# Two expert numbers loaded in every TensorE turn instead of five in every fourth, and row numbers four at a time in SyncE

## The chip, the cores and the metric

The kernel runs on one core of one Trainium2 chip. The metric is the device time of one execution in microseconds (us), lower is better. A core has five engines with instruction streams of their own: TensorE (PE in the profile; PEld is its weight load), VectorE (DVE), ScalarE (ACT), GpSimd (POOL) and SyncE (SP), which issues transfers. They meet through semaphores. A letter q behind an engine's name (PEldq, SPq) stands for an instruction that the engine's own sequencer executes: a wait, a branch, register arithmetic, or a load of numbers from on-chip memory into registers (TENSOR_LOAD).

## The reference

The input is `x` of shape (32, 256, 128): 8192 tokens of width 128. Four sublayers follow each other, and each adds `_layernorm(f(_layernorm(x)))` to `x`: a mixing of positions by a softmax over sines of mean head vectors, three chained projections with tanh, a causal attention whose scores are the product of two rotary dot products, and a mixture of 32 experts. The change is in the last one:

```python
x = hidden_states.reshape(-1, h)
shared_out = _swiglu(x, shared_gate_w, shared_up_w, shared_down_w)
logits = x @ gate_w
topk_ids = jnp.argmax(logits, axis=-1)
scores = jax.nn.sigmoid(jnp.max(logits, axis=-1))[:, None]
order = jnp.argsort(topk_ids)
sorted_x = (x * scores)[order]
g = _grouped_mm(sorted_x, routed_gate_w, tokens_per_expert)
u = _grouped_mm(sorted_x, routed_up_w, tokens_per_expert)
d = _grouped_mm(jax.nn.silu(g) * u, routed_down_w, tokens_per_expert)
return (shared_out + d[jnp.argsort(order)]).reshape(b, s, h)
```

Each token goes to one expert, and which one is known only when the kernel runs.

## The kernel before

The kernel is a sequence of phases, each with one instruction stream per engine written out by hand. `phase_route` computes the logits, scatters each token's row into the memory tensor `expert_rows`, sorted by expert and padded so that every expert begins a tile of 128 rows, and writes a small integer array `tables` in on-chip memory. Its cells 0 to 127 hold, for each tile, the first row in `expert_rows`; cells 128 (`P`) to 255 hold, for each tile, the number of its expert.

`phase_experts` then works through `NT` = 8192/128 + 32 = 96 tiles. All 32 experts' weights lie in on-chip memory (`w13` for gate and up, `w2` for down). The work of a tile is a pipeline of stages spread over turns: in turn t ScalarE scales tile t (`SCALE` = 0), TensorE transposes tile t - 1 (`ROWS_T`), computes gate and up of tile t - 2 (`GATE_UP`), transposes the hidden values of tile t - 4 (`HIDDEN_T`) and multiplies those of tile t - 5 with the down weights (`DOWN`); VectorE adds, measures and sums, GpSimd raises to a power and stores rows by an indirect transfer in turn t - 12 (`STORE`). `turns` writes out the first 16 turns, then makes a loop whose body is 16 turns (`SLOTS`), 5 passes here, and then writes out the rest, to turn 107. Within a turn TensorE's order is: down matmuls into `res_ps` (four of 128 columns in the trace, L1299), transpose into `xsT_ps` (L1307), two transposes into `hidT_ps` (L1313), gate and up into `gu_ps` (L1319). Each has its own wait ahead of it.

TensorE addresses the weights with registers that hold expert numbers, `down_expert` and `gate_expert`. `load_values` (L74, its load is recorded on L76) makes one load instruction for the cells that it is given. Before, TensorE loads five cells every fourth turn (`NUMBERS` = 4, and `DOWN - GATE_UP` = 3 less 2 more cells, so that one window serves both stages), at the head of the turn, ahead of the wait for `hidT_sb`. In the same phase SyncE loads 16 row numbers a pass and then issues 16 transfers of a tile of rows into `taken` (L1270), each of which from tile 16 on waits until a store has left its buffer (`stored`, by `wait_apart`, L71). In `phase_route` ScalarE loads eight numbers and eight, and SyncE eight, eight and one, by the same `load_values` (`write_tails`).

Of the kernel before, what the change touches and what calls it, by code (L numbers as in the profile page):

```python
# [20 lines left out]
P = 128  # L21
# [10 lines left out]
def turns(engine, turn, units, skew, per_pass=2, load=None, apart=2):  # L32

    def run(t, n, lo, hi, loaded):
        if load is None:
            turn(t, n % per_pass, lo, hi)
        else:  # L40
            turn(t, n % per_pass, lo, hi, loaded)

    first = -(-(skew + apart) // per_pass) * per_pass
    last = units - (units - first) % per_pass
    for t in range(first):
        run(t, t, 0, min(t, skew), (0, load(t, 1)) if load else None)
    with engine.Fori(0, (last - first) // per_pass, 1) as passes:
        loaded = load(passes * per_pass + first, per_pass) if load else None
        for n in range(per_pass):
            run(passes * per_pass + (first + n), n, 0, skew, (n, loaded))  # L50
    for t in range(last, units + skew):
        run(t, t, max(0, t - units + 1), skew, (0, load(t, 1)) if load else None)


def at(value):

    return not isinstance(value, int) or value > 0


def wait(engine, sem, value):  # L60

    if at(value):
        engine.wait_ge(sem, value)


def wait_apart(engine, sem, value, passed):


    if at(value):
        engine.wait_ge(sem, value)  # L70
        engine.sem_inc(passed, 1)  # L71


def load_values(nc, engine, cells, largest):  # L74

    _, values = nc.values_load_multi_w_load_instructions(  # L76
        cells, engines=[engine], min_val=0, max_val=largest,
        skip_runtime_bounds_check_because="the tables are made on the chip from counts and clipped to their range")
    return values
# [456 lines left out]
SLOTS = STRIP // DK  # L536
# [239 lines left out]
NE = 32  # L776
# [444 lines left out]
def phase_experts(nc, io, ident, minus_half, passed, weights, rows, tables):  # L1221
# [3 lines left out]
    with ctx:  # L1225
# [9 lines left out]
        SLOTS, STORES, HELD, NUMBERS = 16, 8, 8, 4  # L1235
# [25 lines left out]
        SCALE, ROWS_T, GATE_UP, HIDDEN_T, DOWN, BOTH, NORM, SUM, STORE = 0, 1, 2, 4, 5, 6, 10, 11, 12  # L1261
# [3 lines left out]
        @block.sync  # L1265
        def _(sp):
            def load(t, slot, first_row):
                if at(t - slot):
                    wait_apart(sp, stored[slot % STORES], (t - slot) * (16 // STORES) - (0 if slot >= STORES else 16), passed)
                sp.dma_start(taken[:, slot, :], rows[bass.ds(first_row, P), :]).then_inc(taken_in[slot], 16)  # L1270

            def rows_of(t, n):
                return load_values(nc, mybir.EngineType.SP, tables[0:1, bass.ds(t, n)], NROWS)

            for n, row in enumerate(rows_of(0, SLOTS)):
                load(n, n, row)
            with sp.Fori(1, NT // SLOTS, 1) as pass_of:
                for n, row in enumerate(rows_of(pass_of * SLOTS, SLOTS)):
                    load(pass_of * SLOTS + n, n, row)

        @block.tensor
        def _(pe):
            pe.wait_ge(weights_in, 4 * NU * 16)

            experts = []

            def turn(t, slot, lo, hi):
                par = slot % 2
                q = (par + 1) % 2
                n = slot % NUMBERS  # L1290
                if n == 0:
                    experts[:] = load_values(nc, mybir.EngineType.PE, tables[0:1, bass.ds(t + (P - DOWN), NUMBERS + DOWN - GATE_UP)], NE - 1)
                down_expert, gate_expert = experts[n], experts[n + DOWN - GATE_UP]
                if lo <= DOWN <= hi:
                    u = t - DOWN
                    pe.wait_ge(hidT_sb, u + 1)
                    wait(pe, both_done, u - 1)
                    for i in range(2):
                        last = pe.matmul(res_ps[q][:, :], lhsT=hidT[:, q, i * P:(i + 1) * P],  # L1299
                                         rhs=w2[:, :, :, :].rearrange("p e i f -> p (e i f)")[:, bass.ds(down_expert * (2 * D) + i * D, D)],  # L1300
                                         start=(i == 0), stop=(i == 1))
                    last.then_inc(res_done, 1)
                if lo <= ROWS_T <= hi:
                    u = t - ROWS_T
                    pe.wait_ge(scaled_done, u + 1)
                    wait(pe, xsT_sb, u)
                    pe.transpose(xsT_ps[:, :], scaled[:, q, :], ident[:, :]).then_inc(xsT_done, 1)  # L1307
                if lo <= HIDDEN_T <= hi:
                    u = t - HIDDEN_T
                    pe.wait_ge(hid_done, u + 1)  # L1310
                    wait(pe, hidT_sb, u - 1)
                    for i in range(2):
                        last = pe.transpose(hidT_ps[par][:, i * P:(i + 1) * P], hid[:, par, i * P:(i + 1) * P], ident[:, :])  # L1313
                    last.then_inc(hidT_done, 1)
                if lo <= GATE_UP <= hi:
                    u = t - GATE_UP
                    pe.wait_ge(xsT_sb, u + 1)
                    wait(pe, hid_done, u - 1)
                    pe.matmul(gu_ps[par][:, :, :].rearrange("p g i -> p (g i)"), lhsT=xsT[:, par, :],  # L1319
                              rhs=w13[:, :, :, :].rearrange("p e g i -> p (e g i)")[:, bass.ds(gate_expert * (2 * I), 2 * I)],  # L1320
                              start=True, stop=True).then_inc(gu_done, 1)
            turns(pe, turn, NT, SKEW, SLOTS)

        @block.vector
# [161 lines left out]
```

## Time and profile before

| | us |
|---|---|
| median of 3 runs | 1147.88 |
| lowest and highest | 1145.26, 1150.26 |
| profiled execution | 1150.5 |
| its span, first to last instruction | 1148.8 |
| TensorE busy in the span | 878.1 (76%) |
| GpSimd busy | 764.4 (67%) |
| VectorE busy | 733.5 (64%) |
| ScalarE busy | 617.1 (54%) |

The span is what the profiler recorded of one execution; the execution's own time stands 1.7 us above it. Instructions that a sequencer executes by itself, loads of numbers into registers among them, are not counted as busy. An engine that waits for nothing that the profile shows has its idle time put down to "issue".

### The profile page before, as it was taken

The numbers are of one execution on the slowest core, as the hardware profiler recorded it, in microseconds if no ns is written. First come the engines' busy times: TensorE is split into PE (matmuls) and PEld (weight loads), VectorE is DVE, ScalarE is ACT, GpSimd is POOL, SyncE is SP. The second block draws the span as 40 slices with busy tenths as digits, with TensorE's granted clock in tenths as the row PEclk, the third lists the DMA queues.
The fourth block names the chain that finished last, engine by engine and source line by source line (L and its number), as shares of the span: only waits on it lengthen the run. The fifth ranks groups of instructions, "written<-read, shape, count | busy, mean of one in ns | idle before, by whom it ended". The sixth has DMA issues, their size and how long they took to land. (4 is left out here: it accounts for less than half of the span.)

```text
span 1148.8 us, 25930 instructions
## 1 busy us (share of the span) xinstructions
PE 878.1 (76%) x6851; PEld 562.7 (49%) x6852; DVE 733.5 (64%) x2383; ACT 617.1 (54%) x1434; POOL 764.4 (67%) x1075
## 2 busy tenths in 40 slices
PE   4576675479999999999999864988881588878881
PEld 1254453346666666666666533665551344444440
DVE  5347888536777777777777743687852266666662
ACT  6524554315666666666666632666650366666661
POOL 6357777657778888878888734577773056666665
PEclk9668877558999999999999955999996799999995
DMA  5000000033444444444444418455117422222220
GB/s 155 27 3 1 0 0 1 0 109 92 136 133 134 127 119 134 135 135 124 119 124 135 130 28 256 153 168 166 56 61 173 105 62 76 81 80 77 80 63 1
DMA packets 113551, 108.04 MB, mean 94 GB/s; under 512 B 13958, under 2 KB 106003, under 8 KB 113490
## 3 DMA queue, kind: packets, MB, share of 16 engines
q1 hardware_dynamic: 103746, 92.10, 28.5%
q0 software_dynamic: 6144, 12.71, 3.2%
q10 hardware_dynamic: 3600, 2.54, 1.1%
q8 instruction: 25, 0.41, 0.2%
q14 instruction: 36, 0.29, 0.1%
HBM read 31.49 MB, written 19.15 MB: 44 GB/s over the span
## 5 line engine op out<-in xcount | busy, mean ns | idle before, releaser
L755 ACT COPY second_sb<-s_ps 128x768 f32<-128x768 f32 x256 | 204.2, 798 | 119.5 <-PE s_ps L640 118.2
L706 DVE TENSOR_TENSOR prod<-s_ps,second_sb 128x768 f32<-128x768 f32 x256 | 232.8, 948 | 13.2 <-ACT second_sb L755 13.2
L737 POOL TENSOR_SCALAR_AFFINE_SELECT prod<-prod 128x512 f32<-128x512 f32 x256 | 163.0, 637 | 42.6 <-DVE prod L706 40.1
L698 DVE TENSOR_TENSOR rot_parts<-job_ps,rot_table 128x512 f32<-128x512 f32 x128 | 88.5, 691 | 126.2 <-PE job_ps L623 126.2
L623 PE MATMUL job_ps<-n_sb,wproj 128*128 (+1 forms) x512 | 154.7, 427 | 9.1 <-DVE rot_parts L698 8.2
L640 PE MATMUL s_ps<-queries,keys 32*128 32x256 f32 (+1 forms) x2048 | 147.9, 308 | 10.7 <-ACT second_sb L755 7.6
L640 PEld LDWEIGHTS s_ps<-queries,keys 32*128 32x128 f32 x2048 | 106.6, 190 | 84.9 <-ACT second_sb L755 69.5
L728 POOL TENSOR_TENSOR rot<-rot_parts 128x256 f32<-128x256 f32 x128 | 93.6, 731 | 63.3 <-DVE rot_parts L698 63.3
L1370 POOL DMA_INDIRECT out<-final,taken x96 | 97.7, 1018 | 46.3 <-DVE final L1356 25.3
L653 PE MATMUL yT_ps<-prod,vpad 128*32 128x256 f32 (+1 forms) x2048 | 115.0, 344 | 12.8 <-POOL prod L737 12.8
L1299 PEld LDWEIGHTS res_ps<-w,hidT 128*128 128x128 f32 x384 | 50.7, 191 | 118.1 <-issue 118.1
L623 PEld LDWEIGHTS job_ps<-n_sb,wproj 128*128 128x128 f32 x512 | 92.1, 200 | 32.1 <-DVE rot_parts L698 13.4
L1319 PE MATMUL gu_ps<-w,xsT 128*128 x192 | 100.8, 608 | 0.0
L1299 PE MATMUL res_ps<-w,hidT 128*128 x384 | 68.3, 301 | 40.5 <-DVE both L1341 25.3
L1346 DVE TENSOR_TENSOR hid<-gu_ps,silu 128x256 f32<-128x256 f32 x96 | 40.7, 424 | 88.4 <-ACT silu L1412 88.2
L731 POOL TENSOR_TENSOR split<-rot,split 128x256 fp32r<-128x256 f32 x128 | 93.2, 728 | 4.6 <-ACT split L768 4.6
L1139 POOL DMA_INDIRECT expert_rows<-packed,place_at x64 | 63.5, 992 | 30.2 <-issue 24.1
L768 ACT CAST split<-rot 128x256 fp32r<-128x256 f32 x128 | 52.1, 407 | 58.0 <-POOL rot L728 58.0
L653 PEld LDWEIGHTS yT_ps<-prod,vpad 128*32 128x32 f32 x2048 | 54.9, 112 | 53.3 <-POOL prod L737 22.0
L1395 ACT COPY xsT<-xsT_ps 128x128 f32<-128x128 f32 x96 | 25.5, 266 | 74.0 <-PE xsT_ps L1307 74.0
L1399 ACT ACTIVATE scaled<-taken 128x128 f32<-128x128 f32 x96 | 47.5, 495 | 31.8 <-DMA taken<-expert_rows 31.6
L467 DVE TENSOR_SCALAR n<-x_sb,b_plain_moments,b_plain_rstd 128x128 f32<-128x128 f32 (+1 forms) x128 | 48.5, 445 | 21.5 <-POOL b_plain_rstd L273 21.5
(190 smaller groups left out, 1680.1 us busy)
## 6 DMA issues: line engine op xcount, KB each, us to landing
queries<-split SPq DMA_DIRECT2D x192, 128.0 KB, 2.4
keys<-split SPq DMA_DIRECT2D x192, 128.0 KB, 2.4
taken<-expert_rows SPq DMA_DIRECT2D x96, 129.5 KB, 2.1
x_sb<-in_L_attn_x SPq DMA_DIRECT2D x16, 256.0 KB, 2.8
xT<-n_sb SPq DMA_DIRECT2D x16, 256.0 KB, 2.4
yT<-n_sb SPq DMA_DIRECT2D x16, 256.0 KB, 2.6
w<-in_routed_gate SPq DMA_DIRECT2D x16, 256.0 KB, 3.4
w<-in_routed_up SPq DMA_DIRECT2D x16, 256.0 KB, 3.4
```

The lines of the kernel that those rows point to most:

```text
L623: last = pe.matmul(job_ps[:, s, :], lhsT=wproj[:, k, s, :], rhs=n_sb[:, bass.ds(b * T, T)], start=True, stop=True)
L640: last = pe.matmul(bank[:, side, j * T:j * T + T - j * P], lhsT=keys[bb][strip:strip + STRIP, k, j * P:(j + 1) * P], rhs=queries[bb][strip ...
L653: last = pe.matmul(yT_ps[s * STRIP:(s + 1) * STRIP, j * P:T], lhsT=vpad[bb][:, head:head + STRIP], rhs=prod[:, m % 2, s, j * T:j * T + T - ...
L698: dve.tensor_tensor(parts[:, (k // 2) % 2, :, :], job_ps[:, :, :], table[:, :, :], ALU.mult).then_inc(job_out, 1)
L706: dve.tensor_tensor(prod[:, (k // 2) % 2, 2 * (k % 2):2 * (k % 2) + 2, 0:TRI], s1_ps[k % 2][:, :, 0:TRI], second[:, k % 2, :, :], ALU.mult ...
L728: pool.tensor_tensor(rot[:, j % 2, :], parts[:, j % 2, 0, :], parts[:, j % 2, 1, :], ALU.add).then_inc(rot_done, 1)
L731: pool.tensor_tensor(split[bb][:, j // 2, j % 2, 1, :], rot[:, j % 2, :], split[bb][:, j // 2, j % 2, 0, :].bitcast(FP32), ALU.subtract).t ...
L737: pool.affine_select(tile, tile, pattern=[[0, 2 * J], [1, P]], compare_op=ALU.is_ge, fill=0.0, base=0, channel_multiplier=-1).then_inc(mas ...
L755: act.copy(second[:, k % 2, :, :], s2_ps[:, :, 0:TRI]).then_inc(second_out, 1)
L1299: last = pe.matmul(res_ps[q][:, :], lhsT=hidT[:, q, i * P:(i + 1) * P], rhs=w2[:, :, :, :].rearrange("p e i f -> p (e i f)")[:, bass.ds(do ...
L1319: pe.matmul(gu_ps[par][:, :, :].rearrange("p g i -> p (g i)"), lhsT=xsT[:, par, :], rhs=w13[:, :, :, :].rearrange("p e g i -> p (e g i)")[ ...
L1370: pool.indirect_dma_start(out=out, out_offset=bass.IndirectOffsetOnAxis(ap=taken[:, store_slot, TOKEN_AT:TOKEN_AT + 1].bitcast(U32), axis= ...
```

## The change

In SyncE a function `load_pass` loads the row numbers of a pass four at a time, each four just ahead of the transfers that use them. In TensorE the list `experts` is gone; each turn that has a down stage loads the number of its tile's expert, and each turn that has a gate stage loads the number of that one, one cell each, both at the head of the turn.

```diff
-            for n, row in enumerate(rows_of(0, SLOTS)):
-                load(n, n, row)
+            def load_pass(pass_of):
+                for first in range(0, SLOTS, NUMBERS):
+                    for n, row in enumerate(rows_of(pass_of * SLOTS + first, NUMBERS)):
+                        load(pass_of * SLOTS + (first + n), first + n, row)
+
+            load_pass(0)
             with sp.Fori(1, NT // SLOTS, 1) as pass_of:
-                for n, row in enumerate(rows_of(pass_of * SLOTS, SLOTS)):
-                    load(pass_of * SLOTS + n, n, row)
+                load_pass(pass_of)
...
-            experts = []
+            def expert_at(t):
+
+                return load_values(nc, mybir.EngineType.PE, tables[0:1, bass.ds(t + P, 1)], NE - 1)[0]
...
-                n = slot % NUMBERS
-                if n == 0:
-                    experts[:] = load_values(nc, mybir.EngineType.PE, tables[0:1, bass.ds(t + (P - DOWN), NUMBERS + DOWN - GATE_UP)], NE - 1)
-                down_expert, gate_expert = experts[n], experts[n + DOWN - GATE_UP]
+                if lo <= DOWN <= hi:
+                    down_expert = expert_at(t - DOWN)
+                if lo <= GATE_UP <= hi:
+                    gate_expert = expert_at(t - GATE_UP)
```

## Rows read from the trace of the kernel before

**Rows 1.** Windows, one loop pass: us, busy by engine, TensorE's granted clock, DMA.

```profile
1006.00:1043.00 37.00, 30.33 (x144) 17.17 (x144) 24.42 (x97) 24.27 (x80) 23.71 (x33) 1.00 0.28 80
```

**Rows 2.** Waits from 896 us on: who waited for whom, total, times, longest.

```profile
PEld res_ps L1299 <- issue: 118.1, 97, 2.5
DVE hid L1346 <- ACT silu L1412: 88.2, 95, 31.9
ACT xsT L1395 <- PE xsT_ps L1307: 74.0, 94, 2.1
```

**Rows 3.** Timeline of TensorE's weight loads, 941 to 951 us, first of each turn.

```profile
941.33 0.52 PEld L1299 LDWEIGHTS res_ps<-w,hidT 128*128 128x128 f32 x4 [1.78 <-issue]
...
943.34 0.52 PEld L1299 LDWEIGHTS res_ps<-w,hidT 128*128 128x128 f32 x4 [0.94 <-issue]
...
945.49 0.52 PEld L1299 LDWEIGHTS res_ps<-w,hidT 128*128 128x128 f32 x4 [1.08 <-issue]
...
947.50 0.52 PEld L1299 LDWEIGHTS res_ps<-w,hidT 128*128 128x128 f32 x4 [0.94 <-issue]
...
950.40 0.52 PEld L1299 LDWEIGHTS res_ps<-w,hidT 128*128 128x128 f32 x4 [1.83 <-issue]
```

**Rows 4.** Line L76, whole span: count, duration ns min/median/max, first and last start.

```profile
L76 PEldq TENSOR_LOAD <-tables x26: 1699/1724/1887, 896.5 to 1124.0; - x26
```

**Rows 5.** Line L76, single loads: eight, eight, one, 16 and five numbers.

```profile
L76 SPq TENSOR_LOAD <-tables x1: 747/747/747, 872.2 to 872.2; - x1
L76 ACTq TENSOR_LOAD <-tables x1: 2384/2384/2384, 872.2 to 872.2; - x1
...
L76 SPq TENSOR_LOAD <-tables x1: 372/372/372, 884.3 to 884.3; - x1
...
L76 SPq TENSOR_LOAD <-tables x1: 977/977/977, 896.4 to 896.4; - x1
...
L76 PEldq FUSED_REGOPS  x1: 46/46/46, 948.3 to 948.3; - x1
L76 PEldq TENSOR_LOAD <-tables x1: 1782/1782/1782, 948.4 to 948.4; - x1
```

**Rows 6.** Turns that bound the unrolled and looped stretches; line L1299 in the loop.

```profile
906.85 0.27 PEld L1299 LDWEIGHTS res_ps<-w,hidT 128*128 128x128 f32 x1 [0.57 <-issue]
...
931.70 0.41 PEld L1299 LDWEIGHTS res_ps<-w,hidT 128*128 128x128 f32 x3 [1.86 <-issue]
...
1003.00 0.52 PEld L1299 LDWEIGHTS res_ps<-w,hidT 128*128 128x128 f32 x4 [1.06 <-issue]
...
1006.55 0.52 PEld L1299 LDWEIGHTS res_ps<-w,hidT 128*128 128x128 f32 x4 [2.48 <-issue]
...
1117.54 0.52 PEld L1299 LDWEIGHTS res_ps<-w,hidT 128*128 128x128 f32 x4 [1.88 <-issue]
...
1125.91 0.93 PEld L1299 LDWEIGHTS res_ps<-w,hidT 128*128 128x128 f32 x4 [1.55 <-issue]
...
L1299 PEld LDWEIGHTS res_ps<-w,hidT x320: 186/189/192, 931.7 to 1114.9; 128*128 128x128 f32 x160
```

**Rows 7.** The chain that ended last, from the stage's start: start, us, what.

```profile
896.44 0.98 SPq L76
...
897.60 2.01 DMA taken<-expert_rows
...
899.63 0.50 ACT scaled L1399
```

**Rows 8.** SyncE's own waits in this stage: total, times, longest.

```profile
SPq L71 <- DMA out<-final,taken: 150.1, 79, 20.0
```

**Rows 9.** Clock beside idle stretches: windows, TensorE's timeline, gate pairs in the chain.

```profile
125.00:130.00 5.00, 1.45 (x6) 0.92 (x6) 3.75 (x17) 0.66 (x3) 4.86 (x5) 0.88 0.00 0
780.00:800.00 20.00, 16.91 (x105) 11.91 (x104) 16.63 (x81) 12.52 (x35) 15.56 (x19) 1.00 0.51 166
...
128.75 1.09 PE L413 MATMUL n2T_ps<-ident,n 128*128 128x128 f32 x4 [3.55 <-DVE n L467]
...
788.76 0.65 PE L964 MATMUL n4T_ps<-ident,n 128*128 128x128 f32 x4 [0.93 <-ACT n L1194]
...
901.87 1.71 PE gu_ps L1319 x2
...
914.71 0.87 PE gu_ps L1319 x2
```

## The prediction, made before the result was known

> **What bounds the kernel now.** I read the times and the whole-page profile first, and then only the stage that the change touches. It runs from about 896 us to the end, and the reader is to see three things in it. First, the windows: over one pass of the expert loop TensorE is busy 30.33 of 37.00 us and keeps the upper clock (granted 1.00) [rows 1]. Second, the waits of the stage: the largest item is TensorE's weight load of `res_ps`, the first of a turn, 118.1 us in 97 waits put down to "issue", that is, to no other engine; VectorE and ScalarE wait for each other and for TensorE [rows 2]. Third, the turns by themselves: that weight load starts at 941.33, 943.34, 945.49, 947.50 and 950.40, so four turns last 2.01, 2.15, 2.01 and 2.90 us [rows 3]. The long one is every fourth, where `slot % NUMBERS` is 0 and TensorE's queue loads five expert numbers. The records of that line give the reason: one TENSOR_LOAD of five numbers takes 1699 to 1887 ns, median 1724, 26 times [rows 4]. It stands in TensorE's queue ahead of the turn's first wait, so nothing of the turn can be dispatched before it ends. Part of it hides under the gate matmul of the turn before; the rest is the extra 0.8 to 0.9 us. So the stage goes at the pace of TensorE's one queue, and what it pays for loading numbers is paid on the path that sets the end.
>
> **The change on TensorE.** Removed: one load of five numbers every fourth turn. Added: two loads of one number in every turn. 192 single loads take the place of 27, and the count of numbers (192 against 135) matters less than what a load costs before its first number.
>
> *Cost of a loaded turn without its load.* The load at 948.4 took 1.782 us in the turn that lasted 2.90 [rows 3, 5]. The rest of that turn, which is the queue's own dispatch from the turn's first weight load to the load of numbers and on from its end to the next one, is 2.90 - 1.78 = 1.12 us. That includes one register operation for the address, which starts 0.1 us ahead of the load [rows 5]. A second load adds its own address, 0.10, and the gap behind it, about 0.06 (an estimate: the gap between the address operation's end, 948.3 + 0.046, and the load's start). In the loop a turn then lasts 1.28 + 2L, where L is the time of a one-number load on TensorE. In the unrolled turns the addresses are constants, so 1.12 - 0.10 + 0.06 = 1.08 + 2L. This holds as long as it is over the turn without a load, (2.01 + 2.15 + 2.01)/3 = 2.06 us, which other waits set.
>
> *What L is.* No one-number load runs on TensorE in this trace, so I bound it. Low end: 1.70/5 = 0.34 us (1.70 is the shortest load of five), if every nanosecond were per number. High end: 1.70 us, if none were. Nearer rows: SyncE loads one number in 0.372 us and 16 in 0.977, that is, 0.332 + 0.040 per number; ScalarE loads eight in 2.384 us, beginning with SyncE's eight (0.747) [rows 5]. A straight line through TensorE's five (1.70) and ScalarE's eight (2.384) has 0.228 us per number, and so 0.79 for one. If TensorE has SyncE's fixed part and all the rest is per number, the rest is (1.70 - 0.53)/5 = 0.234 and one number costs 0.372 + 0.234 = 0.61. If it is SyncE's time multiplied (2.384/0.747 = 3.19), one costs 1.19. I take 0.70, halfway between the two lines that use a fixed part and a price per number, because ScalarE's and SyncE's loads of eight both show a price per number; the multiplied one stays as a rival.
>
> The Trainium skill, "DMA: Bandwidth & Descriptors", section "Latency and other measured facts", puts the floor of a tensor load at about 600 ns. It speaks against the change: a floor is paid once for each load, however few numbers it brings. By that figure as L the sum below would give 1166 us. No load on TensorE here has fewer than five numbers, so the trace cannot yet confirm it.
>
> *The sum.* In the loop there are 80 turns from 931.70 to 1117.54 (320 weight loads, four a turn), 185.84 us, or 2.32 a turn [rows 6]. They include five passes' ends, of which 1003.00 to 1006.55 is one: 3.55 us, 0.65 over the ordinary loaded turn's 2.90 [rows 3, 6]; I keep this 0.65, as the branch goes on being paid ahead of a load. New: 80 x (1.28 + 1.40) + 5 x 0.65 = 214.4 + 3.25 = 217.65, so +31.8. Unrolled turns before the loop: 906.85 to 931.70 are 11 turns, 24.85 us [rows 6]; new 11 x 2.48 = 27.3, so +2.4. Behind the loop the four turns from 1117.54 to 1125.91 last 2.09 each [rows 6]; two of them get both loads, 2 x (2.48 - 2.09) = +0.8; the others get one load or none and stay. The turns ahead of 906.85 get one load or none where they had five numbers, under matmuls at the lower clock (a gate pair of 1.71 us against 0.87 later [rows 9]): 0.
>
> What is queued behind TensorE's loads is the whole turn: the down matmuls, on which VectorE's `both` waits, then the transposes, on which ScalarE's `xsT` and VectorE's `hidT` wait, then the gate matmul. All of them come later by the same amount and none has to catch up, so I add nothing for them.
>
> **The change on SyncE.** Sixteen row numbers in one load become four loads of four. By SyncE's line a load of four costs 0.332 + 4 x 0.040 = 0.49 us (ends: 0.37 and 0.75, the loads of one and of eight [rows 5]). At the start of the stage the load stands on the chain: 0.98 us of loading, the row transfer of 2.01, then ScalarE's `scaled` [rows 7]. The first transfer leaves 0.49 us sooner: -0.5. In the loop three more loads a pass cost 4 x 0.49 - 0.98 = 1.0 us of SyncE's time. SyncE waits there 150.1 us in 79 waits for stores to come free [rows 8], 1.9 us at each, so the new loads hide under these waits. If that cover were gone it would be 5 x 1.0 = 5 us.
>
> Sum: 31.8 + 2.4 + 0.8 - 0.5 = +34.5. The profiled execution took 1150.5 us (span 1148.8, and 1.7 around it), 0.2% above the median of the runs shown. **1150.5 + 34.5 = 1185 us.** Each 0.1 us in L moves it by 2 x 93 turns x 0.1 = 18.6 us.
>
> **Rivals.**
> - *Mostly per number.* L is 0.61: a loop turn lasts 2.50, the loop +17.4, unrolled turns and end +0.9, start -0.5: 1168 us. For it: SyncE's fixed part is only 0.33. Against: ScalarE's and TensorE's rows leave a larger one by their line. The floor of the skill's page named above lies by this rival.
> - *Mostly fixed.* L is 1.19: a loop turn lasts 3.66, the loop +110.2, unrolled +13.2, end +2.7, start -0.5: 1276 us. For it: TensorE's five against SyncE's line (1.70/0.53 = 3.2) has the same ratio as ScalarE's eight. Against: register operations take 46 ns on TensorE, so its queue isn't slower in everything.
> - *Faster: short loads slip under the gate matmul.* If L is near the low end, 0.34, 1.28 + 0.68 = 1.96 is under the 2.06 of a turn without loads. The five-number bump is gone: loop 80 x 2.06 + 3.25 - 185.84 = -17.8, unrolled -2.2, start -0.5: 1130 us. It decides below L = 0.70 - 34.5/186 = 0.515. For it: SyncE's single load of 0.372. Against: TensorE's load of five is three times what SyncE's line gives for five.
> - *The clock falls as well.* TensorE now idles in every turn rather than every fourth. In the second stage the clock is granted only 0.88 around an idle stretch of 3.55 us, at 128.75; in the routing stage, with one of 0.93, it stays at 1.00 [rows 9]. A loaded turn already idles about a microsecond and the clock holds [rows 1], so I give this little. If it fell for the whole stage the gate pair would take 1.71 instead of 0.87; about half of that 0.85 is hidden under the loads (an estimate), so some 0.4 a turn on 93 turns, +37: 1222 us.
>
> **How the numbers follow.** The forecast (L from 0.65 to 0.86, 1176 to 1215 us) has 0.40, mostly per number 0.22, mostly fixed 0.18, faster 0.10, no change (L within 0.03 of 0.515) 0.04, the clock 0.06. The range for 8 in 10 goes from L = 0.54 to L = 1.11, 1155 to 1262 us: it leaves out the faster cases and the upper part of the mostly fixed one. Within 0.5% of the time before is about what a measurement of this kernel can't tell from no change. Faster by more than that: 0.10; same: 0.05; slower: 0.85.
>
> **What would show it.** In the changed kernel's trace: 192 TENSOR_LOADs on TensorE of one duration, which is L; turns of even length, 1.28 + 2L in the loop, with no bump at every fourth; the wait of the `res_ps` weight load for "issue" grown in every turn; SyncE's loads near 0.49 us, its waits for stores still long, and the first transfer half a microsecond sooner; clock 1.00 through the loop. I am wrong if L is under 0.5, if two loads that follow each other overlap, or if turns are longer than 1.28 + 2L, which would mean that something behind the loads had become late too.

## The result: faster, and where the time came from

The changed kernel takes 1129.91 us (median of 4 runs, 1129.29 to 1131.12) against 1147.70 for the kernel before: a ratio of 0.9846, 95% interval 0.9823 to 0.9869. It is 17.8 us faster. The forecast was 1185 us, with a range from 1155: wrong in direction. The rival *short loads slip under the gate matmul*, at 1130 us and a chance of 0.10, is what happened. One of the six runs of a repetition of the changed kernel, reported as the last experiment, took 2841.24 us and is left out of its median.

One thing has to be put right first. The text ahead of this, title included, speaks of five numbers in TensorE's old load. There are seven: `NUMBERS + DOWN - GATE_UP` = 4 + 5 - 2 = 7. I had subtracted wrongly. So the 27 old loads brought 189 numbers and not 135, about as many as the 192 now.

The loads of the changed kernel's trace, line L76 (count, duration in ns as minimum/median/maximum, first and last start):

```profile
L76 PEldq TENSOR_LOAD <-tables x192: 294/301/494, 898.1 to 1104.6; - x192
...
L76 SPq TENSOR_LOAD <-tables x27: 297/302/1814, 871.7 to 1084.0; - x27
```

They answer to [rows 4, 5]. One number costs TensorE 0.301 us. That is under the low end (0.34) that I had set, which came from 1.70/5. SyncE's loads of four cost 0.302, no more than one number does.

The turns, by the first weight load of each (TensorE's timeline, start, us, and idle before it), beside [rows 3]:

```profile
940.73 0.52 PEld L1304 LDWEIGHTS res_ps<-w,hidT 128*128 128x128 f32 x4 [1.02 <-issue]
...
942.79 0.52 PEld L1304 LDWEIGHTS res_ps<-w,hidT 128*128 128x128 f32 x4 [0.99 <-issue]
...
944.89 0.52 PEld L1304 LDWEIGHTS res_ps<-w,hidT 128*128 128x128 f32 x4 [1.02 <-issue]
...
946.95 0.52 PEld L1304 LDWEIGHTS res_ps<-w,hidT 128*128 128x128 f32 x4 [0.99 <-issue]
```

Turns of 2.06, 2.10 and 2.06 us, and no bump of 2.90 at every fourth. The wait of that weight load for "issue" falls from 118.1 us [rows 2] by 17.5, about the whole gain:

```profile
PEld res_ps L1304 <- issue: 100.6, 96, 1.5
```

The stretches and one pass's end, as in [rows 6]:

```profile
904.73 0.19 PEld L1304 LDWEIGHTS res_ps<-w,hidT 128*128 128x128 f32 x1 [0.57 <-issue]
...
927.79 0.30 PEld L1304 LDWEIGHTS res_ps<-w,hidT 128*128 128x128 f32 x2 [1.06 <-issue]
...
993.76 0.52 PEld L1304 LDWEIGHTS res_ps<-w,hidT 128*128 128x128 f32 x4 [1.08 <-issue]
...
996.10 0.52 PEld L1304 LDWEIGHTS res_ps<-w,hidT 128*128 128x128 f32 x4 [1.27 <-issue]
...
1097.85 0.52 PEld L1304 LDWEIGHTS res_ps<-w,hidT 128*128 128x128 f32 x4 [0.94 <-issue]
...
1106.21 0.93 PEld L1304 LDWEIGHTS res_ps<-w,hidT 128*128 128x128 f32 x4 [1.21 <-issue]
```

The 80 turns of the loop take 170.06 us, 2.126 each, where they took 185.84: -15.8. The 11 unrolled turns take 23.06 in place of 24.85: -1.8. The four behind the loop take 8.36 in place of 8.37. At a pass's end the turn lasts 2.34 in place of 3.55: there a long load had been paid beside the branch. How much of the branch is still paid was not taken apart.

The start of the stage in the chain that ended last, as in [rows 7] (start, us, what), then SyncE's waits as in [rows 8] and one loop pass as in [rows 1]:

```profile
894.85 0.31 SPq L76
...
895.34 2.09 DMA taken<-expert_rows
```

```profile
SPq L71 <- DMA out<-final,taken: 131.9, 79, 19.2
```

```profile
962.00:996.00 34.00, 30.39 (x144) 17.20 (x144) 24.41 (x96) 24.26 (x81) 23.86 (x33) 1.00 0.32 85
```

From the start of SyncE's load to TensorE's first weight load of `res_ps` it is 904.73 - 894.85 = 9.88 us, before 906.85 - 896.44 = 10.41: -0.5. Together -0.5 - 1.8 - 15.8 = -18.1, against 17.8 by the medians. The two spans, 1148.8 and 1129.4, differ by 19.4: the stage also begins 1.6 us sooner in this trace, and what follows these turns takes 0.3 longer (23.19 against 22.89); the routing phase in front of it was not changed, and the start differs from one trace to another (896.16 in a second trace of the same kernel, below). TensorE does the same 30.4 us of work in a pass of 34 us as in one of 37, at the upper clock.

What was to be explained is the price of a load: 0.30 us for one number, 1.70 for seven on TensorE, 0.30 for four on SyncE, 2.38 for eight on ScalarE.

### The profile page after: what moved, and what is told of

It reads as the page before. It is cut to its first block and busy times, and to the rows that moved or that the text cites. A ratio compares the mean times of both kernels' runs of the same rounds, so it can differ in the third digit from the quotient of the medians.

```text
span 1129.4 us, 26205 instructions
## 1 busy us (share of the span) xinstructions
PE 879.0 (78%) x6851; PEld 563.3 (50%) x6852; DVE 732.6 (65%) x2383; ACT 616.4 (55%) x1434; POOL 763.3 (68%) x1075
## 5 line engine op out<-in xcount | busy, mean ns | idle before, releaser
L1382 POOL TENSOR_SCALAR e_rstd<-e_moments 128x2 f32<-128x2 f32 x48 | 10.8, 224 | 68.8 <-DVE e_moments L1366 68.7
```

## The experiments

**Sizes and positions by themselves.** The theories: a price for each number; a step behind four numbers; or a price that depends on where the window begins.

```diff
             pe.wait_ge(weights_in, 4 * NU * 16)
+            def measured(values):
+                for value in values:
+                    pe.matmul(spare_ps[:, :], lhsT=ident[:, :], rhs=..., start=True, stop=True)
+            measured(load_values(nc, mybir.EngineType.PE, tables[0:1, 128:129], NE - 1))
+            measured(load_values(nc, mybir.EngineType.PE, tables[0:1, 128:130], NE - 1))
...
+            measured(load_values(nc, mybir.EngineType.PE, tables[0:1, 131:138], NE - 1))
```

> The kernel before, with eleven extra loads at the head of TensorE's stream in the expert stage, each followed by one small matmul for every number loaded, so that the numbers are used: 1, 2, 3, 4, 5, 6, 7 and 8 numbers beginning at a multiple of four cells, then 4, 5 and 7 beginning three cells after one. The output is unchanged. Price per number: 0.07 us and 0.23 for each number, so 0.30, 0.53, 0.77, 1.00, 1.23, 1.47, 1.70, 1.93. Step behind four: 0.30 for one to four, about 1.7 for seven and between for five and six. Alignment: seven from a multiple of four is far under 1.7 and seven from three cells after it is 1.7, and four from there is dearer than four from a multiple.

Measured, from L76 in narrow windows: 1, 2, 3, 4, 5, 6, 7 and 8 numbers from cell 128, then 4, 5 and 7 from cell 131. The run took 1162.17 us with these loads at its head; only the loads' rows are read.

```profile
L76 PEldq TENSOR_LOAD <-tables x1: 498/498/498, 896.0 to 896.0; - x1
...
L76 PEldq TENSOR_LOAD <-tables x1: 558/558/558, 896.7 to 896.7; - x1
...
L76 PEldq TENSOR_LOAD <-tables x1: 782/782/782, 897.6 to 897.6; - x1
...
L76 PEldq TENSOR_LOAD <-tables x1: 338/338/338, 898.8 to 898.8; - x1
...
L76 PEldq TENSOR_LOAD <-tables x1: 603/603/603, 899.7 to 899.7; - x1
...
L76 PEldq TENSOR_LOAD <-tables x1: 837/837/837, 901.1 to 901.1; - x1
...
L76 PEldq TENSOR_LOAD <-tables x1: 1056/1056/1056, 902.8 to 902.8; - x1
...
L76 PEldq TENSOR_LOAD <-tables x1: 602/602/602, 904.9 to 904.9; - x1
...
L76 PEldq TENSOR_LOAD <-tables x1: 1021/1021/1021, 906.5 to 906.5; - x1
...
L76 PEldq TENSOR_LOAD <-tables x1: 1245/1245/1245, 908.1 to 908.1; - x1
...
L76 PEldq TENSOR_LOAD <-tables x1: 1701/1701/1701, 910.1 to 910.1; - x1
```

The reader is to see that more numbers can cost less: four cost 0.338 where three cost 0.782, and eight cost 0.602 where seven cost 1.056. And the same seven cost 1.056 from cell 128 and 1.701 from cell 131. The first two theories fail on these rows, and the third has its signs. What fits in size is a price by pieces: four cells that begin at a multiple of four come as one piece, and every other cell is a piece of its own. From cell 128, four are one piece, seven are four (one of four and three singles), eight are two; from cell 131 seven are seven. A piece costs about 0.23 us ((1.701 - 1.021)/3 from the unaligned loads), beside a fixed 0.07 (0.30 - 0.23). Loads without a piece of four come out within 0.03 of this, those with one 0.04 to 0.08 above it. The very first load has about 0.2 more. The five from cell 131 cost 1.245, as five pieces, though its last four cells begin at 132: the beginning of the window decides for all of it. "Pieces" is a description that fits the times; what the sequencer does inside was not seen.

The old window began at `t + P - DOWN` = t + 123 with t a multiple of four, so always three cells past a multiple: seven pieces, 0.07 + 7 x 0.23 = 1.68, measured 1.70 at the least and 1.72 at the median [rows 4].

**Each part of the change alone.** SyncE's old code in the changed kernel, then SyncE's new code in the kernel before; the diffs are the two halves of the change's own.

> Only TensorE's part of the change; SyncE loads 16 row numbers a pass as before. If the loads of TensorE carry the whole gain: 1130 to 1131 us, 0.985 of before. If the change of SyncE carries it: 1147 us, 1.00.

> Only SyncE's part: four row numbers at a time; TensorE loads as before. If it is worth only the earlier first transfer, about 0.6 us less than before, 0.999, which cannot be told from no change. If SyncE's loads delayed the rows in the loop: well under that, up to the whole 18 us.

TensorE's part alone: 1131.59 us, ratio 0.9864 (0.9834 to 0.9893). SyncE's part alone: 1147.55 us, 0.9984 (0.9968 to 1.0001), which can't be told from no change. TensorE's loads carry the gain. The traces say so too: the loop's 80 turns take 170.07 us with TensorE's part (927.43 to 1097.50) and 185.91 with SyncE's (929.12 to 1115.03), as in the changed kernel and the kernel before. In the second kernel's trace TensorE still has its load of the old price:

```profile
L76 PEldq TENSOR_LOAD <-tables x26: 1698/1726/1887, 894.9 to 1121.4; - x26
```

**Two windows of four in every fourth turn.**

```diff
-                    experts[:] = load_values(nc, mybir.EngineType.PE, tables[0:1, bass.ds(t + (P - DOWN), NUMBERS + DOWN - GATE_UP)], NE - 1)
-                down_expert, gate_expert = experts[n], experts[n + DOWN - GATE_UP]
+                    experts[:] = [load_values(nc, mybir.EngineType.PE, tables[0:1, bass.ds(t + (P - ago), NUMBERS)], NE - 1) for ago in (DOWN, GATE_UP)]
+                down_expert, gate_expert = experts[0][n], experts[1][n]
```

> The kernel before, but every fourth turn TensorE loads two windows of four numbers (down and gate) in two loads, in place of one window of seven. Price per number: two loads of 1.0 us make the loaded turn 1.28 + 2.0 = 3.28 us in place of 2.9, so 24 x 0.4 = 9 us slower than before, 1157 us. Step behind four: two loads of 0.3 make it 1.28 + 0.6 = 1.88, under the 2.06 of a turn without loads, so as fast as the changed kernel, 1130 us.

1160.96 us, ratio 1.0109 (1.0084 to 1.0133): slower than before. Both windows begin off a multiple of four (t + 123 and t + 126), and each load costs what four pieces cost. Its loads, and a loaded turn of 3.31 us (947.09 to 950.40):

```profile
L76 PEldq TENSOR_LOAD <-tables x49: 995/1002/1072, 900.7 to 1133.5; - x49
```

```profile
947.09 0.52 PEld L1299 LDWEIGHTS res_ps<-w,hidT 128*128 128x128 f32 x4 [0.94 <-issue]
...
950.40 0.52 PEld L1299 LDWEIGHTS res_ps<-w,hidT 128*128 128x128 f32 x4 [2.24 <-issue]
```

By the time alone this would have passed for a price per number. The sizes above and the next run tell the two apart.

**Only the position moved.** The expert numbers stand one cell further in the table, so that the same window of seven begins at a multiple of four.

```diff
+            line_of = rank_ps[0:1, 2:4, :].rearrange("o n p -> o (n p)")
-            dve.tensor_copy(tables[0:1, 0:2 * P], rank_ps[0:1, 2:4, :].rearrange("o n p -> o (n p)")).then_inc(tables_set, 1)
+            dve.tensor_copy(tables[0:1, 0:P + 1], line_of[:, 0:P + 1])
+            dve.tensor_copy(tables[0:1, P + 1:2 * P], line_of[:, P:2 * P - 1]).then_inc(tables_set, 1)
...
-                    experts[:] = load_values(nc, mybir.EngineType.PE, tables[0:1, bass.ds(t + (P - DOWN), NUMBERS + DOWN - GATE_UP)], NE - 1)
+                    experts[:] = load_values(nc, mybir.EngineType.PE, tables[0:1, bass.ds(t + (P + 1 - DOWN), NUMBERS + DOWN - GATE_UP)], NE - 1)
```

> The kernel before, with the expert numbers one cell further in the table, so that the window of seven that TensorE loads every fourth turn begins at a multiple of four cells (one more small copy in the routing stage). Same count of numbers and loads. If a load costs by the count of its numbers: 1.7 us and 1148 us, as before. If by its accesses (four cells from a multiple of four in one, other cells one each): one and three, 1.06 us as measured by itself, loaded turn 1.12 + 1.06 = 2.18, some 0.7 us off 24 turns: 1132 to 1133 us.

1133.90 us, ratio 0.9869 (0.9833 to 0.9905), with as many loads of as many numbers as before. The load fell to 1.059 us, and the loaded turn from 957.85 to 960.03 lasts 2.18 as the sum 1.12 + 1.06 says:

```profile
L76 PEldq TENSOR_LOAD <-tables x25: 1053/1059/1067, 900.8 to 1106.0; - x25
```

```profile
957.85 0.52 PEld L1301 LDWEIGHTS res_ps<-w,hidT 128*128 128x128 f32 x4 [0.94 <-issue]
960.03 0.52 PEld L1301 LDWEIGHTS res_ps<-w,hidT 128*128 128x128 f32 x4 [1.12 <-issue]
```

**A window of eight from a multiple of four,** with SyncE as in the changed kernel; TensorE's line is set against that of the run above.

```diff
-                    experts[:] = load_values(nc, mybir.EngineType.PE, tables[0:1, bass.ds(t + (P + 1 - DOWN), NUMBERS + DOWN - GATE_UP)], NE - 1)
+                    experts[:] = load_values(nc, mybir.EngineType.PE, tables[0:1, bass.ds(t + (P + 1 - DOWN), 8)], NE - 1)
```

> SyncE as in the changed kernel; TensorE loads one window every fourth turn as before, of eight numbers, from a multiple of four cells (table one cell further, as in the run with seven). By accesses: two, 0.60 us as measured by itself, loaded turn 1.12 + 0.60 = 1.72, under the 2.06 of a turn without loads: as the changed kernel, 1129 to 1130 us, or up to 1 us under it if the two loads a turn are not hidden whole. By count: 8 numbers are dearer than seven, over 1148 us.

1130.75 us, ratio 0.9832 (0.9803 to 0.9861), with loads of 0.594 us. That is the changed kernel's time with one load in four turns in place of eight:

```profile
L76 PEldq TENSOR_LOAD <-tables x26: 588/594/782, 897.3 to 1106.8; - x26
```

**No loads in TensorE.** Every tile is computed with expert 0's down and expert 1's gate and up weights, so this run's output is not the reference's.

```diff
-                    down_expert = expert_at(t - DOWN)
+                    down_expert = 0
...
-                    gate_expert = expert_at(t - GATE_UP)
+                    gate_expert = 1
```

> The changed kernel without loads in TensorE: every tile is computed with the down weights of expert 0 and the gate weights of expert 1, so the output is not the reference's. The floor of a turn. If the two loads of a turn are hidden whole: 1128 to 1131 us, as the changed kernel. If they still cost what is over their cover: under 1125 us.

1124.55 us, ratio 0.9776 (0.9743 to 0.9809): 5.4 us below the changed kernel and 6.2 below the run with a window of eight. By the mark that I had set, under 1125, the loads would still cost something. The turns themselves speak against it. In the run with eight, a load stands in one turn of four:

```profile
L76 PEldq TENSOR_LOAD <-tables x2: 592/593/594, 945.7 to 954.1; - x2
```

```profile
942.83 0.52 PEld L1304 LDWEIGHTS res_ps<-w,hidT 128*128 128x128 f32 x4 [1.08 <-issue]
...
946.99 0.52 PEld L1304 LDWEIGHTS res_ps<-w,hidT 128*128 128x128 f32 x4 [1.08 <-issue]
...
951.15 0.57 PEld L1304 LDWEIGHTS res_ps<-w,hidT 128*128 128x128 f32 x4 [1.08 <-issue]
```

The two turns from 942.83 hold the load at 945.7, the two from 946.99 hold none, and both pairs last 4.16 us. So do two turns of the changed kernel with four loads (942.79 to 946.95) and two of the kernel before with none (941.33 to 945.49 [rows 3]). In the run without loads a pair lasts 4.03:

```profile
947.30 0.52 PEld L1304 LDWEIGHTS res_ps<-w,hidT 128*128 128x128 f32 x4 [1.04 <-DVE hidT L1340]
...
951.33 0.52 PEld L1304 LDWEIGHTS res_ps<-w,hidT 128*128 128x128 f32 x4 [1.04 <-DVE hidT L1340]
```

In such turns, then, the loads cost nothing, and the 0.13 a pair (over the loop's 40 pairs 164.49 us, 926.67 to 1091.16, against 170.06) has another source. With constant numbers the weights' addresses need no register operations either. The changed kernel makes two for the down matmuls in every turn (five turns in this row); the run without loads has none:

```profile
L1304 PEldq FUSED_REGOPS  x10: 46/46/46, 942.7 to 951.1; - x10
```

The first of them stands right ahead of the turn's first weight load, and its 0.05 us is near the 0.07 a turn that is missing. No run takes away these operations alone, so that they are the difference is not shown. The waits of the run without loads show what its turns wait for: VectorE's copy of `hidT`, where the changed kernel has "issue".

```profile
PEld res_ps L1304 <- DVE hidT L1340: 90.1, 91, 1.6
DVE hid L1351 <- ACT silu L1417: 79.2, 92, 30.4
```

**A third load in every turn,** the down expert's number again for the second down matmul.

```diff
-                    down_expert = expert_at(t - DOWN)
+                    down_expert = [expert_at(t - DOWN), expert_at(t - DOWN)]
...
-                                         rhs=...[:, bass.ds(down_expert * (2 * D) + i * D, D)],
+                                         rhs=...[:, bass.ds(down_expert[i] * (2 * D) + i * D, D)],
```

> The changed kernel with a third load in each turn (the down expert's number a second time, for the second of its two matmuls). By the queue's sum, 1.12 + 0.06 + 0.16 + 3 x 0.30 = 2.24 us a turn against 2.08: 93 x 0.16 = 15 us over the changed kernel, 1145 us. If loads hide whatever their count, or follow each other faster: 1130 us.

1139.84 us, ratio 0.9906 (0.9876 to 0.9937): 9.9 us over the changed kernel where the sum said 15. The cover ends between two loads and three. A turn of it, 948.09 to 950.28, lasts 2.19 against 2.24 by the sum:

```profile
948.09 0.52 PEld L1304 LDWEIGHTS res_ps<-w,hidT 128*128 128x128 f32 x4 [1.19 <-issue]
950.28 0.52 PEld L1304 LDWEIGHTS res_ps<-w,hidT 128*128 128x128 f32 x4 [1.12 <-issue]
```

```profile
L76 PEldq TENSOR_LOAD <-tables x3: 308/308/312, 948.9 to 949.7; - x3
```

The three loads run from 948.9, one behind the other, so loads don't overlap each other. The two of the same cell follow without the 0.06 that the sum had put between them, and without it the sum is 2.18. Over the loop the 80 turns take 178.97 us (929.86 to 1108.83), 8.9 more than the changed kernel's 170.06.

**The same price on ScalarE.** In the routing stage ScalarE's loads of eight began at cell 273, one past a multiple; SyncE's at 256. This kernel gives SyncE 16 tails and ScalarE 17, so that ScalarE begins at 272.

```diff
-            mine = (NE + 1 - half + 1) // 2
+            mine = (NE + 1 + half) // 2
```

> The changed kernel, and in the routing stage ScalarE writes 17 blank tails from a cell that is a multiple of four and SyncE 16 (before: ScalarE 16 from one cell past a multiple, SyncE 17). A test of the price by accesses on another engine. If it holds for ScalarE: its load of eight falls from 2.4 us to 0.6 to 0.8 (two accesses and a first load's surcharge), its second eight from 3.5 to under 2, its transfers leave up to 4 us sooner, and the expert stage begins up to 2 us sooner, 1128 to 1130 us. If ScalarE is dear by itself: 2.4 us again and no change. A gain of 2 us is 0.2% and lies at the edge of what the times can tell; the trace decides.

> The changed kernel once more, on the same chip, to set the one above beside it: 1130 us, ScalarE's first load of eight 2.4 us.

ScalarE's first eight fell from 2.371 us (the changed kernel on the same chip) to 0.763, beside SyncE's 0.749. First the kernel with 17 tails, where the two engines' first loads and second loads are the ends of each range; then the changed kernel, whose ScalarE starts with 2.371:

```profile
L76 SPq TENSOR_LOAD <-tables x2: 749/1206/1662, 874.0 to 881.0; - x2
L76 ACTq TENSOR_LOAD <-tables x2: 763/1252/1740, 874.0 to 881.0; - x2
```

```profile
L76 ACTq TENSOR_LOAD <-tables x1: 2371/2371/2371, 872.2 to 872.2; - x1
```

So ScalarE is no dearer than SyncE at the same place; the place was. The size is not explained in full: eight pieces and a first load's 0.2 would be 2.11, and ScalarE's 2.371 is 0.26 above it. The second loads of eight, behind eight issued transfers, took 1.66 and 1.74 although they too begin at a multiple of four; why was not taken apart. The time did not follow: 1132.50 us, ratio 0.9852 (0.9833 to 0.9871), against 0.9831 (0.9813 to 0.9849), 1129.64 us, for the changed kernel. The loads saved 3.3 us on ScalarE (2.371 + 3.717 against 0.763 + 1.740 and 0.297 for the one number more), but the expert stage's first load starts 23.5 us behind the first load of the tails (874.02 to 897.55), where it was 24.0 (872.19 to 896.16). What ends that stretch was not taken apart further.

## Why the prediction was wrong, step by step

- **What bounds the kernel, and that TensorE's queue sets the stage's pace:** right. Of the stage's 18.1 us 17.6 lie in the turns, and TensorE's part alone has all of it.
- **A loaded turn is 1.12 us and its load; a second load adds 0.16; 2.06 is the least:** right within 0.05, as long as registers address the weights. The turn with seven from a multiple lasted 2.18 (sum 2.18), the one with two fours 3.31 (sum 3.28), the one with three loads 2.19 (sum 2.24). For the changed kernel it gives 1.28 + 2 x 0.301 = 1.88, under 2.06, and the turns shown are 2.06 and 2.10: the branch of the sum with 1.28 + 2L, on which the forecast stood, did not hold.
- **What L is:** this step failed, and with it the sign. I took 0.70; it is 0.30. Two mistakes made it. The first was the count, five in place of seven: the low end would have been 1.70/7 = 0.243 and not 0.34, so the true value lay outside my bounds. The second was deeper: I read three engines' loads as one price per number and three fixed parts, when one price by pieces fits TensorE's, comes near SyncE's and leaves 0.26 of ScalarE's 2.37. I laid a line through TensorE's load and ScalarE's, and both began off a multiple of four, while SyncE's load of 16 began on one. With the count put right, the line would have had 2.384 - 1.70 = 0.68 per number and a fixed part below nothing, a sign that these rows lie on no one line; SyncE's fixed part plus the rest per number would still have given 0.372 + (1.70 - 0.61)/7 = 0.53, that is, about no change. The engines' ratio of 3.2, on which the rival at 1276 us rested, was a matter of position and not of engine, and its likeness on TensorE came from the miscount: with seven it is 1.70/0.61 = 2.8.
- **The floor of a tensor load:** the Trainium skill, "DMA: Bandwidth & Descriptors", section "Latency and other measured facts", has about 600 ns. The trace doesn't agree: 192 loads on TensorE have a median of 301 ns and a least of 294. SyncE's single number in [rows 5], 372 ns, already lay under it. The measurement decides.
- **The rest of the stage comes later or earlier by the same amount:** right, in the direction that I had not forecast.
- **The end of a pass and the turns behind the loop:** the 0.65 that was kept for each pass's end is 0.24 (2.34 against 2.10), and the +0.8 behind the loop is nothing.
- **SyncE:** the first transfer sooner by 0.49 us: it left 0.67 sooner behind the load's start (1.16 before, 0.49 now), and 0.5 of that reached TensorE's first weight load of `res_ps`. A load of four was put at 0.49 and costs 0.30. The loads stayed hidden: SyncE still waits 131.9 us for stores.
- **The clock:** stayed at 1.00 through the pass, so that rival fell; TensorE's idle stretches of 1.0 us in each turn did not change it.
- **The range:** it went from L = 0.54 upward and left out the low end although a row of the trace, SyncE's single number at 0.372, pointed there; I had given the case 0.10.

## What to carry to other kernels

A load of numbers into registers is paid on the path that sets the end only where it exceeds what the engine waits for anyway; here 0.6 us in every turn cost nothing, while 1.7 in every fourth cost 18 us. The duration follows where the window begins as well as its count: a table shifted by one cell took 1.70 to 1.06 us, and eight numbers from a multiple of four cost 0.59. Before fitting a price to instructions of one kind, work out from the code what each of them moves and from where, and count it twice.

## What the runs showed of the hardware that was not expected

A load of four 4-byte numbers costs 0.30 to 0.34 us if it begins at a multiple of four cells and 1.0 if it begins two or three cells past one; eight from a multiple cost 0.59 to 0.60 us on TensorE and 0.75 to 0.76 on SyncE and ScalarE as their first load of the stage. One number costs 0.30 on TensorE; on SyncE, behind the transfers that it had issued, the same kind of load took 0.372 in the kernel before and 0.557 in the changed one, so one row of it is no firm fixed part.
